# Attention and feed-forward on eight cores: the products with V in one PSUM bank, three banks for projections, and earlier loads at the stage change

**Profiler page.** How to read it: one execution, slowest core, us unless ns; L and a number is a source line. 1 busy time by engine, 2 the same in 40 slices (tenths; PEclk the granted TensorE clock), 3 DMA queues, 4 the chain that set the end, 5 groups by cost and what they waited for, 6 DMA issues and landing times.

```text
span 1718.8 us, 29337 instructions; the slowest of 8 cores (1712.8 to 1718.8 us)
## 1 busy us (share of the span) xinstructions
PE 1642.9 (96%) x11460; PEld 740.2 (43%) x11460; DVE 987.2 (57%) x1594; ACT 707.7 (41%) x1004; POOL 333.9 (19%) x374
## 2 busy tenths in 40 slices
PE   4899999999999999989799999999999999999997
PEld 2344444444444444444344444444444444444443
DVE  3667888878888878897253524435334253452222
ACT  3455675766666676667221312213123132131211
POOL 2133444444444444444100000000000000000000
PEclk9999999999999999999899999999999999999999
DMA  9612454555645412445642343323334234333102
GB/s 219 122 50 55 81 124 75 93 109 94 119 74 118 75 44 75 115 157 173 220 129 105 110 98 112 109 98 123 74 123 118 79 112 108 112 105 78 50 6 80
DMA packets 131890, 177.20 MB, mean 103 GB/s; under 512 B 68912, under 2 KB 101808, under 8 KB 128944
## 3 DMA queue, kind: packets, MB, share of 16 engines
q1 hardware_dynamic: 126096, 135.48, 26.7%
q0 software_dynamic: 5664, 39.85, 12.4%
HBM read 132.31 MB, written 67.11 MB: 116 GB/s over the span
## 4 chain that ended last, share of the span: by engine, by line
PE 87%; DVE 6%; DMA 2%; issue 2%; ACT 2%; SPq 0%; DVEq 0%; ACTq 0%
PE ps L596 26%; PE ps L576 23%; PE ps L557 12%; PE ps L548 6%; PE ps L451 5%; PE ps L513 5%; PE ps L485 4%; PE ps L496 3%; DMA cl_sb<-ctx 2%; DVE neg_sb L671 1%; PE ps L474 1%; PE ps L528 1%; DVE neg_sb L674 1%; DMA xe_sb<-x 1%; ACT pT_sb L788 1%
## 5 line engine op out<-in xcount | busy, mean ns | idle before, releaser
L576 PE MATMUL ps<-x2T_sb,w_sb 128*128 128x512 bf16 x1952 | 426.0, 381 | 13.5 <-DVE ha_sb L718 10.7
L788 ACT ACTIVATE pT_sb<-ps 128x1024 bf16<-128x1024 f32 x320 | 327.2, 1023 | 213.2 <-PE ps L496 173.8
L866 POOL TENSOR_TENSOR pT_sb<-pT_sb,masks_sb 128x512 bf16<-128x512 bf16 (+1 forms) x320 | 307.7, 962 | 471.0 <-ACT pT_sb L788 470.9
L671 DVE TENSOR_REDUCE neg_sb<-ps 128x2 f32<-128x1024 f32 (+2 forms) x256 | 304.6, 1190 | 84.4 <-PE ps L451 84.1
L576 PEld LDWEIGHTS ps<-x2T_sb,w_sb 128*128 128x128 bf16 x1952 | 191.5, 98 | 246.7 <-DVE ha_sb L718 11.2
L596 PE MATMUL ps<-w2a_sb,hb_sb 128*128 128x512 bf16 x1024 | 226.2, 379 | 0.0
L725 DVE TENSOR_TENSOR f_sb<-ps,b_sb 128x1024 f32<-128x1024 f32 x32 | 39.2, 1224 | 298.8 <-PE ps L596 298.8
L596 PEld LDWEIGHTS ps<-w2a_sb,hb_sb 128*128 128x128 bf16 x1024 | 100.3, 98 | 120.7
L557 PE MATMUL ps<-xnT_sb,wk_sb 128*128 128x512 bf16 (+1 forms) x576 | 143.5, 377 | 6.2 <-ACT kT_sb L800 3.6
L557 PE MATMUL ps<-xnT_sb,wq_sb 128*128 128x512 bf16 (+1 forms) x576 | 135.8, 363 | 9.0 <-DVE v_sb L703 0.8
L548 PE MATMUL ps<-wv_sb,xnT_sb 128*128 128x512 bf16 x544 | 138.9, 380 | 2.0 <-ACT qT_sb L807 0.8
(11 more groups left out here) (80 smaller groups left out, 1401.1 us busy)
## 6 DMA issues: line engine op xcount, KB each, us to landing
x_sb<-x SPq DMA_DIRECT2D x62, 512.0 KB, 5.4
ctx<-cx_sb SPq DMA_DIRECT2D x64, 256.0 KB, 2.7
cl_sb<-ctx SPq DMA_DIRECT2D x32, 512.0 KB, 5.5
x<-x_sb SPq DMA_DIRECT2D x32, 512.0 KB, 3.0
xo_sb<-x SPq DMA_DIRECT2D x32, 512.0 KB, 3.8
o<-f_sb SPq DMA_DIRECT2D x32, 512.0 KB, 2.9
w1b<-w POOLq DMA_DIRECT2D x8, 1024.0 KB, 11.5
w2b<-w POOLq DMA_DIRECT2D x8, 1024.0 KB, 11.3
```

The costliest lines, as they stand in the source:

```text
L576: mm = pe.matmul(ps_h[n % 4], w1[:, ci * 1024 + e8 * 128:ci * 1024 + e8 * 128 + 128], x2T[:, e8 * 512:e8 * 512 + 512], start=(e8 == 0), st ...
L671: v.reduce_max(nb[:, 2 * p:2 * p + 2], ps_S.rearrange("p (h k) -> p h k", h=2)[:, :, 0:n], axis=AX, negate=True)._wait_ge(s_S, pair_no(u, ...
L788: a.activation(pT[u % 2][:, 1024 * p:1024 * p + 1024], ps_T, ACT.Exp)._wait_ge(s_T, pair_no(u, p)).then_inc(s_ex, 1)
L866: g.tensor_tensor(part, part, mask, op=ALU.mult)._wait_ge(s_ex, pair_no(u, p)).then_inc(s_mk, 1)
```

**Timings so far.**

| what | before |
|---|---|
| time, median of 3 runs | 1720.67 us (1718.88 to 1722.21) |
| the profiled execution's own time | 1720.35 us |
| its span, slowest core (all: 1712.8 to 1718.8) | 1718.8 us |
| TensorE matmul busy | 1642.9 us, 96% |
| VectorE busy | 987.2 us, 57% |
| ScalarE busy | 707.7 us, 41% |
| GpSimd busy | 333.9 us, 19% |
| TensorE busy, 60 to 160 us | 94.23 of 100 us |
| TensorE busy, 260 to 450 us | 186.80 of 190 us |
| TensorE busy, 650 to 850 us | 178.44 of 200 us |
| TensorE busy, 1050 to 1500 us | all of it |

**Reference program.**

```python
def _L0_attn_ref(hidden_states, Wq, bq, Wk, bk, Wv, bv):
    q = split_heads((hidden_states @ Wq.T + bq) * scale)
    k = split_heads(hidden_states @ Wk.T + bk)
    v = split_heads(hidden_states @ Wv.T + bv)
    ctx = _sliding_window_attn(q, k, v, S)      # softmax over |i - j| <= 256
    return ctx.transpose(0, 2, 1, 3).reshape(B, S, E)

def _L0_ffn_ref(hidden_states, W1, b1, W2, b2):
    h = jax.nn.relu(jnp.einsum('bsh,hi->bsi', hidden_states, W1) + b1)
    return jnp.einsum('bsi,ih->bsh', h, W2) + b2

x = L0_attn_hidden_states
x = x + _layernorm(_L0_attn_ref(_layernorm(x), Wq, bq, Wk, bk, Wv, bv))
x = x + _layernorm(_L0_ffn_ref(_layernorm(x), W1, b1, W2, b2))
```

**Change tried.** The products of both heads go to one bank, `ps_V`, by turns: before the first product of a head, TensorE waits until the context of the head before it has been scaled (`s_cx`). The bank that this frees becomes a third one for projections and `mT`, so that an entry waits for the entry three before it. `mT` comes behind the extra pieces of its slot (Q's first half block, in most units) instead of in front of them. V's blocks of the third group stand in slots 27 to 39, a whole block to a slot, where they were spread in halves over slots 26 to 43. The load of the first rows of the feed-forward network's second step (`ld`, 1, 0) is issued at slot 311 of the attention stage, and every later `ld` right behind the first half of the preparation before it, so ahead of that one's store of x2. The scaled bias of Q is made by ScalarE instead of VectorE. The second stage waits for all projections to be emptied one block earlier. Lines that only turn `% 2` into `% 3` are cut.

```diff
--- before.py
+++ after.py
@@ -113,7 +113,6 @@
     for c in range(4, 8):
         parts += kq(0, c) + kq(1, c) + late[len(late) * (c - 4) // 8 * 2:len(late) * (c - 3) // 8 * 2]
     spread(parts, 6, 25)
-    spread(vee(2, 0) + vee(2, 1), 26, 43)
     for i in range(4):
         extra[-6 + i] += [("l0", 8 + i), ("l1", 8 + i)]
         extra[2 * i].append(("ap", 8 + i))
@@ -140,6 +139,9 @@
                 extra[s0 - lead - 9 + 2 * i].append(("ap", t))
                 extra[s0 - lead - 7 + 2 * i].append(("tr", t))
             extra[s0 - lead - 10] += [("rs", BATCH_OF[4 * g]), ("nm", BATCH_OF[4 * g])]
+    whole = vee(2, 0) + vee(2, 1)
+    for i, s in enumerate((27, 29, 30, 32, 34, 35, 37, 39)):
+        extra[s] += whole[2 * i:2 * i + 2]
     for k in range(4):
         s0 = 245 + 14 * k
         extra[s0 - 2].append(("ld", 0, k))
@@ -147,6 +149,7 @@
             extra[s0 + 4 + (3 * i + 1) // 2].append((step, 0, k))
     for i in range(16):
         extra[50 + 11 * i].append(("cast", i % 2 + 1, i // 2))
+    extra[311].append(("ld", 1, 0))
     for s, piece in ((270, 6), (273, 7), (288, 4), (290, 5), (292, 0), (294, 2), (308, 1), (309, 3)):
         extra[s].append(("w1", piece))
     for s, piece in ((303, 0), (304, 2), (322, 1), (322, 3)):
@@ -163,9 +166,9 @@
         u, r = divmod(s - 7, 5)
         if 0 <= u < NU and r < 4:
             order += [("PV", u, 2 * r), ("PV", u, 2 * r + 1)]
+        order += extra[s]
         if s % 5 == 3 and (s + 2) // 5 < NU:
             order.append(("mT", (s + 2) // 5))
-        order += extra[s]
     return order
 
 
@@ -187,10 +190,10 @@
             step_of, m = (i - len(H_EARLY), 5) if s == 0 else (i, 8)
             if s + 1 < NST and step_of >= 0:
                 k, r = divmod(step_of, m)
-                if r == 0:
-                    order.append(("ld", s + 1, k))
                 if r == m // 2:
                     order += [(step, s + 1, k) for step in PREP[:4]]
+                    if k < 3 or s + 2 < NST:
+                        order.append(("ld", s + 1 + (k + 1) // 4, (k + 1) % 4))
                 if r == m - 1:
                     order += [(step, s + 1, k) for step in PREP[4:]]
         if s + 1 < NST:
@@ -303,8 +306,8 @@
     ps = nc.alloc_psum_tensor("ps", [128, 4096], F32)
     ps_S = ps[:, 0:1024]
     ps_T = ps[:, 1024:2048]
-    ps_V = [ps[:, 2048 + 512 * i:2048 + 512 * i + 260] for i in range(2)]
-    ps_J = [ps[:, 3072 + 512 * i:3584 + 512 * i] for i in range(2)]
+    ps_V = ps[:, 2048:2308]
+    ps_J = [ps[:, 2560 + 512 * i:3072 + 512 * i] for i in range(3)]
     ps_h = [ps[:, 512 * i:512 * (i + 1)] for i in range(4)]
     ps_f = [ps[:, 2048 + 1024 * i:3072 + 1024 * i] for i in range(2)]
 
@@ -469,9 +472,9 @@
             elif kind == "mT":
                 u = it[1]
                 n = use[it]
-                pe.wait_ge(*emptied[user[n - 2]])
+                pe.wait_ge(*emptied[user[n - 3]])
                 for i in range(4):
-                    mm = pe.matmul(ps_J[n % 2][:, 128 * i:128 * i + 128],
+                    mm = pe.matmul(ps_J[n % 3][:, 128 * i:128 * i + 128],
                                    mh[u % 2][:, 128 * i:128 * i + 128], ident[:], start=True, stop=True)
                     if i == 0:
                         mm._wait_ge(s_mh, 2 * u + 2)
@@ -504,13 +507,13 @@
                 head = 2 * j + hd
                 if k == 0:
                     pe.wait_ge(*emptied[("v", 4 * g + 7, 1 if j >= 4 else 0)])
-                if qi == 0 and u > 0:
-                    pe.wait_ge(s_cx, 2 * u + hd - 1)
+                if qi == 0 and 2 * u + hd > 0:
+                    pe.wait_ge(s_cx, 2 * u + hd)
                 first = first_key(g, qi)
                 for t in range(first, qi + 5):
                     col = (2 * PAIR_OF[t] + hd) * 512 + 128 * qi
                     vs = (4 * g + t) % VRING * VW + 65 * head
-                    mm = pe.matmul(ps_V[hd][:, 65 * qi:65 * qi + 65], pT[u % 2][:, col:col + 128],
+                    mm = pe.matmul(ps_V[:, 65 * qi:65 * qi + 65], pT[u % 2][:, col:col + 128],
                                    v_sb[:, vs:vs + 65], start=(t == first), stop=(t == qi + 4))
                     if t == first and k == 0:
                         mm._wait_ge(s_mk, 5 * (u + 1))
@@ -518,7 +521,7 @@
             elif kind == "pj":
                 name, half = it[1], it[2]
                 n = use[name]
-                out = ps_J[n % 2]
+                out = ps_J[n % 3]
                 if name[0] == "h":
                     ci = name[2]
                     if half == 0:
@@ -557,8 +560,8 @@
                         mm = pe.matmul(out[:, 0:m], w[:, c * 1024 + e8 * 128:c * 1024 + e8 * 128 + 128],
                                        xnT[g % 3][:, e8 * 512 + a:e8 * 512 + a + m],
                                        start=(e8 == 0), stop=(e8 == 7))
-                    if e8 == 0 and n >= 2:
-                        mm._wait_ge(*emptied[user[n - 2]])
+                    if e8 == 0 and n >= 3:
+                        mm._wait_ge(*emptied[user[n - 3]])
                 if half == 1:
                     mm.then_inc(s_pj, 1)
         pe.wait_ge(s_ex, 5 * NU)
@@ -583,7 +586,6 @@
                 n = 4 * s + tt
                 if n == 0:
                     pe.wait_ge(s_cx, 2 * NU)
-                if n == 1:
                     pe.wait_ge(s_ja, n_a)
                     pe.wait_ge(s_jv, n_v)
                 if n >= 2:
@@ -656,8 +658,6 @@
                 v.scalar_tensor_tensor(nm[:, i:i + m], mv[:].rearrange("p (i two) -> p i two", two=2)[:, i:i + m, 0],
                                        -1.0, rs[:, i:i + m], op0=ALU.mult, op1=ALU.mult)._wait_ge(
                     s_rs, n + 1).then_inc(s_nm, 1)
-                if n == 1:
-                    v.tensor_scalar_mul(bqs[:], bq[:], 0.125)._wait_ge(s_const, 16 * 5).then_inc(s_set, 1)
             elif kind == "pt" and it[2] == 1:
                 t = it[1]
                 v.tensor_copy(turn_view(t, 1), turn_bank(t, 1).rearrange("p (c t) -> p c t", c=4))._wait_ge(
@@ -684,7 +684,7 @@
             elif kind == "PV" and it[2] % 4 == 3:
                 u, hd = it[1], it[2] // 4
                 n = 2 * u + hd
-                pv = ps_V[hd].rearrange("p (q d) -> p q d", d=65)
+                pv = ps_V.rearrange("p (q d) -> p q d", d=65)
                 r4_ = rl[:, 4 * hd:4 * hd + 4]
                 if n >= 2:
                     v.wait_ge(s_cx, n - 1)
@@ -790,9 +790,10 @@
             elif kind == "pj" and it[2] == 1 and it[1][0] in ("k", "q"):
                 name = it[1]
                 g, c = name[1], name[2]
-                out = ps_J[use[name] % 2]
+                out = ps_J[use[name] % 3]
                 if name == ("k", 0, 0):
-                    a.wait_ge(s_const, 16 * 5)
+                    a.activation(bqs[:], bq[:], ACT.Copy, scale=0.125)._wait_ge(s_const, 16 * 5).then_inc(s_set, 1)
+                if name == ("q", 0, 0):
                     a.wait_ge(s_set, 6)
                 if name[0] == "k":
                     t0, m = tiles_of(g)[0], 128 * len(tiles_of(g))
```

More of the change, by code:

```diff
@@ L703, in vector_program @@
                 v.tensor_tensor(slot[:, 520 * hv:520 * hv + 520].rearrange("p (h d) -> p h d", d=65)[:, :, 0:64],
-                                ps_J[use[name] % 2].rearrange("p (h d) -> p h d", d=64),
+                                ps_J[use[name] % 3].rearrange("p (h d) -> p h d", d=64),
                                 bv[:, 512 * hv:512 * hv + 512].rearrange("p (h d) -> p h d", d=64),
@@ L782, in scalar_program @@
                 u = it[1]
-                a.copy(mT[u % 2][:], ps_J[use[it] % 2])._wait_ge(s_pj, filled[it]).then_inc(s_ja, 1)
+                a.copy(mT[u % 2][:], ps_J[use[it] % 3])._wait_ge(s_pj, filled[it]).then_inc(s_ja, 1)
             elif kind == "T":
@@ L812, in scalar_program @@
                 ci = name[2]
-                a.activation(h_of(ci), ps_J[use[name] % 2], ACT.Relu, bias=b1[:, ci:ci + 1])._wait_ge(
+                a.activation(h_of(ci), ps_J[use[name] % 3], ACT.Relu, bias=b1[:, ci:ci + 1])._wait_ge(
                     s_pj, filled[name]).then_inc(s_ja, 1)
```

**Predicted.** With TensorE 98 to 99% busy in the attention stage, only its gaps could shrink. Gains of 10 (loads), 2 (third bank) and 5 us (turn) sum to 17 us, giving 1703.5 us, between 1695 and 1713.

**Outcome.** New time over old: 0.9843, so faster.

The changed kernel takes 1693.44 us (1692.71 to 1693.92, 4 runs) where the kernel before takes 1720.12 us (1718.88 to 1722.21, 4 runs): a ratio of 0.9843, 95% interval 0.9826 to 0.986, or 26.7 us. That it would be faster held; the forecast 1703.5 us was 10 us too high, and its range ended at 1695, 1.6 us above the result. An execution can fall into a slower state, in which the cores of one die run some per cent longer; all times here are medians of the executions that did not.

A forecast was written before the change was run, and what follows sets the result against it.

The forecast's parts named there:

- The turn of the maximum's rows: Attention stage, 64 pairs: placed behind Q's half block, it removes a 0.28 us gap, 18 us at most; 5 us counted.
- The third projection bank: Prelude: it takes most of TensorE's 4.4 us wait for ScalarE's eviction of K; loads bound much, so 2 us.
- The loads of the stage change: Start of the feed-forward stage: earlier loads start the preparation chain one step ahead, gaining 10 of 12.2 us of waits.
- The shared V bank: Attention stage: the added wait on the first head's scaling, ending 0.66 us before the next products, counts nothing.
- The strongest counter-case of the forecast: Attention stage: VectorE late in most pairs, products wait some 0.4 us for the shared bank, 26 us, ending at 1730 us.

**Why the direction was right and the gain too small.**

The change makes the kernel 26.7 us faster, and three parts of it make that gain. Put back one at a time in the changed kernel, they cost 10.1 us (the turn of the maximum's rows in front of Q's half block), 8.8 us (two projection banks instead of three) and 5.9 us (the loads of the stage change where they were). The forecast had the same three parts in its sum, with 5, 2 and 10 us: the main cause of the larger gain is that two of its terms, the turn and the third bank, were taken too small, at 7 us together where the runs show 18.9 us. Prices in time carry some us of uncertainty, because the slowest core can lose up to 7.1 us in one stray wait of TensorE, which moves from run to run; the medians of stretches over the eight cores are steadier, and stand beside the prices.

- **The turn of the maximum's rows: forecast 5 us, measured 10.1 us.** The trace before showed a gap of 0.28 us between the turn and Q's first weight load, and the forecast counted 64 of them, 18 us at most, and held that most of it would come back in front of the next scores. That step failed. From the products with V to the next scores it took 1.94 us before (605.42 less 603.48 us) and takes 1.56 us now:

```profile
603.48 0.47 PE L513 MATMUL ps<-v_sb,pT_sb 128*128 128x65 bf16 x10
...
603.93 0.40 PE L474 MATMUL ps<-ident_sb,mh_sb 128*128 128x128 bf16 x4
...
604.46 1.02 PE L557 MATMUL ps<-xnT_sb,wq_sb 128*128 128x512 bf16 x4
...
605.42 0.39 PE L451 MATMUL ps<-kT_sb,qT_sb 64*128 64x384 bf16 x4
```

The start times of single matmuls, as medians of units 18 to 45 on all cores, give three gaps: 0.16 us from the last product to the turn, 0.36 us from the turn to Q and 0.31 us from Q to the scores, where the same pairs of instructions, or their like, follow each other after 0.03, 0.06 and 0.22 us when nothing holds them. So 0.53 us were lost in a unit, nearly twice the gap that the forecast saw. With the turn behind Q all three are gone. The forecast was right that a part comes back: the scores now follow the turn after 0.21 us instead of 0.06, held by VectorE's reduction of the maximum. But that is 0.15 us and not most of the saving. The difference, 0.38 us, is what the step of a unit falls by, from 2.08 us in a run with the turn alone moved back to 1.70 us, in 42 of the 64 units (10 to 51); in most of the others nothing changes. That would be 16 us; some of it is given back elsewhere, as 0.37 us in one later step of units 23, 31, 39 and 47, and the stretch from unit 8 to 63 is 12.4 us shorter than with the turn in its old place.

The middle gap was TensorE's queue working through five wait instructions, 0.106 us apart, with only the turn's short matmuls (four, 0.056 us apart) to hide them. Behind the products with V the waits run while the array still works. That it is the instructions and not what they wait for was shown by a run with the turn in its old place and four waits left out that had been met long before: the step falls by 0.30 of the 0.38 us, and the kernel takes 1692.18 us instead of 1703.5. What is left, 0.08 us a unit, fits the turn's wait for the second part of the maximum, which VectorE finished 0.06 us before the turn began; that part was not isolated.

- **The third projection bank: forecast 2 us, measured 8.8 us.** The forecast looked at the wait for K's eviction in the prelude (4.4 us, of which 3.6 in one piece) and took the other bank waits for nothing. That step failed. For the prelude alone it was right: up to the first scores the changed kernel takes 45.7 us with two banks and 43.6 with three. But in the units up to the eighth, projection blocks stand densely, and a bank comes free only when ScalarE gets to its eviction, behind an exponential of about 1.03 us and, in the kernel before, the copy of the turned maximum (V's blocks are evicted by VectorE). The waits of the kernel before show seven of this kind, of 0.3 to 0.8 us, 4.8 us together. With two banks in the changed kernel one step is longer by 0.5 to 1.2 us in most of the units 2 to 9, and the prelude and the units up to the eighth take 9.5 us more. In the middle of the stage the third bank gives nothing: 8 units take 89.9 us with two banks or three. The size does not hang on the new places of V's blocks, which raise it in the units from the fourth to the eighth (60.6 us with two banks, 57.0 with three; with V's halves 55.8 and 54.4): with V's halves the prelude and the units up to the eighth take 168.0 us with two banks and 159.5 with three (these two runs differ in the turn's place too, which moves this stretch by 0.2 us).

- **The loads of the stage change: forecast 10 us, measured 10.2 us in the stretch up to the first matmul with W2 (48.4 us before, 38.2 after).** With the loads put back where they were, the stretch of the changed kernel grows by 8.7 us, its time by 5.9; put into the kernel before together with the shared bank, they shorten the stretch by 10.7 us and the time by 11.1. This step held, and its mechanism in detail: the first preparation step found its data, the second load stood in the chain instead, landing at 834.85 us, 18.4 us into the stage (forecast: about 21 us into it). TensorE's waits there fell from 13.5 us (10.7, 1.5 and 1.3) to 2.3 us. The granted clock, 0.73 on average in the 25 us around the long wait before, stayed at 1.00.

- **The shared V bank: forecast nothing, measured nothing.** In the kernel before with this bank and the early loads alone, 8 units in the middle take 92.6 us, as before. The strongest counter-case of the forecast, a wait of 0.4 us in most pairs for 26 us in all, did not occur: in the changed kernel the scaling always ends at least 0.15 us before the next products, and within a unit mostly 0.27 us.

- **V's blocks in whole: not in the forecast, a loss.** With V's third group spread in halves as before, the changed kernel takes 1689.04 us, 4.4 us less, and the four units from the fourth to the eighth take 54.4 instead of 57.0 us. Of these 2.6 us, 1.9 are TensorE's longer wait for VectorE's reduction of the maximum, 3.4 us against 1.5.

The sum of the forecast was thus too small because a repeated short gap and a repeated short wait were discounted, while the one long wait was sized well.

**What to carry to other kernels.**

Where one engine is busy all the time, look at what happens once in every unit: 0.38 us in 42 of the 64 units were worth about as much as the wait of 10.7 us at the stage change, and the instructions of four waits that had already been met were 0.30 of the 0.38 us. Count in how many units the gap really stands, and measure it between the matmuls on both sides, not from one row. Leave out a wait that an earlier instruction of the same queue has already had, or put it behind enough queued work. How many buffers an engine needs depends on how late the evicting engine gets to them, and that is read from the evicting engine's queue in the dense stretch, not from the average.

**What the runs showed of the hardware.**

Wait instructions whose semaphores had been met followed each other in TensorE's queue after 0.106 us, which is not short beside a 128x128 matmul every 0.056 us; five of them behind four such matmuls left a gap of 0.30 us, and behind the products with V none. The profile counts such instructions as busy on no engine, and TensorE's busy share is 96% in both kernels although a step of 42 units fell from 2.08 to 1.70 us: the share could not have told of it, the start times of neighbouring matmuls did.

In these eight traces TensorE's queue also stood now and then for 1.0 to 5.1 us with no releaser, at places that moved from run to run and from core to core. It went on each of the 38 times 0.9 to 1.6 us behind the end of a 16 KB transfer on the queue that carries instructions, which came 18 to 21 us after the one before it instead of about 11. That it waited for its instructions fits all 38, but was not tested.
